# Exchanging the homes of the cross-attention buffers and the experts' output matrices in a decoder-layer kernel, with 16 identity products behind the last merge

## The chip, the cores and the metric

One core of a Trainium2 chip runs the whole program. The metric is the time of one execution on the device, in microseconds; the engines are TensorE (PE, weight loads PEld), VectorE (DVE), ScalarE (ACT), GpSimd (POOL) and SyncE (SP).

## The reference

One decoder layer on x of 4 x 1024 tokens by 256, in float32, with a layer norm after each of three parts:

```python
x = _layernorm(x + attn(x))          # 16 heads of 16, relative position bias
x = _layernorm(x + xattn(x, ctx))    # 77 context rows of 192 per batch, query rows masked
x = _layernorm(x + ffn(x))           # 8 experts, top 2 per token

# ffn
scores = softmax(xf @ Wg.T); expert_weights, expert_indices = top_k(scores, 2)
h1 = _lora_in(xf, W1, b1, A1, B1); h3 = _lora_in(xf, W3, b3, A3, B3)
y_e = _lora_out(silu(h1) * h3, W2, b2, A2, B2)
y = einsum('te,ted->td', gates, y_e)
```

Each expert matrix has a low-rank part of rank 16 (`A`, `B`). Merged with the matrix once, it costs nothing per token: W2 + B2 A2 is what "merging the output matrices" makes here.

## The kernel before, in words

The program is written out by hand for each engine: `@block.sync`, `@block.tensor`, `@block.scalar`, `@block.vector` and `@block.gpsimd` are five instruction streams, each in order, held together by semaphores only. A wait stops everything behind it on its engine. The order of the lines within a stream is the schedule.

There are three stages: self-attention, then `cross_block` (the output projection of self-attention, first norm, cross-attention, second norm, routing), then `experts`.

`cross_block` (line 1187) walks 8 chunks of 512 tokens (`NCH`, `CH`). For chunk n: GpSimd scales the attention output (`scale`), TensorE projects it in two halves (`project`, L1329), VectorE adds the residual and normalises, GpSimd keeps a copy for later (`keep_x1`, L1865), TensorE turns the rows (`turn_x1`, L1339), makes queries (`queries`, L1349), logits (`logits_of`, L1365), ScalarE exponentiates, TensorE makes outputs (`outputs`, L1377) and turns them back (`turn_outputs`, L1388), VectorE divides, adds and normalises (`divide` L1687, `normalise2` L1712). Then routing: TensorE turns the normalised rows (`turn_x2`, L1397), ScalarE copies them (`copy_x2`, L1580), TensorE makes gate products (`gate`, L1407) and turns them (`turn_gates`, L1414), VectorE takes the top two (`choose_experts`), TensorE ranks them by triangular products (`ranks`, L1061 to L1079), VectorE computes each row's place, and GpSimd scatters the rows into `sorted` (`scatter`, L1176). Chunks overlap: while chunk n+1 attends, chunk n is routed. Behind the last chunk VectorE makes tables of the 71 tiles (`make_tables`), with one product that spreads them over the partitions (L1525).

The tensor `big` is four regions of `WSIZE` = 8192 floats per partition. The first two hold the merged input matrices of the experts (`w1`, `w3`). The third is the home of the output matrices `w2` (`big_views`, line 1181), 1024 floats for each of 8 experts. The fourth is used by the experts stage as a ring of three weight sets (`w_now`, line 2398), 6144 floats. Until the experts need regions three and four, the cross buffers lie there, taken in order from `CrossSpace` (line 1202): before, the probabilities `pT_rows` (6144) and the attention outputs `oT` (2048) fill exactly region three; `oc`, `recb`, `x1`, `x1m`, `xT`, `qT`, `x2`, `x2T` (1024 each) fill region four.

The output matrices come in four loads of 1 MB, two experts each (`load_w2`, L1308, on SP's queue), in the order of `w2_pairs` (line 971). Each load waits for what still uses its place. The merge is eight units `low_rank2(u)` on TensorE: two experts, half of the matrix; two identity products of the matrix as it is (L1446, 512 columns each) and four low-rank products (L1452) add up in PSUM (`ps_l`), and ScalarE copies the sum back over the matrix (`copy_w2`, L1553). Unit u waits for the copy of unit u-2 (`late_copied`) and for its load (`f2_loaded` for loads 0 and 2, `w2_loaded` for loads 1 and 3). Before: units 0 and 1 stand ahead of the last chunk's `turn_x2`, units 2 and 3 behind the last `ranks`, units 4 to 7 behind the spreading product.

`experts` runs 71 tiles of 128 rows. GpSimd gathers a tile's rows (L2489; the first gather waits for all scatters), TensorE turns them (`turn_x`, L2535), ScalarE copies (L2575), TensorE multiplies by the input matrices (`hidden`, L2546) and, behind VectorE and ScalarE, by the output matrix (`out`, L2556); GpSimd adds the rows to the result by an indirect DMA (L2500), each behind the one before. SP loads the tile's input matrices from regions one and two into the ring (L2474); its third set waits for the first gather. TensorE's stream runs straight from the last `low_rank2` into `turn_x(0)`, `hidden(0)`, `turn_x(1)`, and then waits for all eight copies (`late_copied`).

Of the kernel before, what the change touches and what calls it, by code (L numbers as in the profile page):

```python
# [17 lines left out]
P = 128  # L18
B, S, D = 4, 1024, 256
T = B * S  # L20
H, HD = 16, 16
KT = D // P
# [6 lines left out]
CH = 512  # L29
# [940 lines left out]

def w2_pairs():

    return [(q, i, m) for q, i in ((1, 0), (0, 0), (0, 1), (1, 1)) for m in range(2)]


def routing_space(nc, ctx):
# [210 lines left out]
def cross_block(nc, io, cc, sa, ro, x2_all, big, stage, block):  # L1187


    with ExitStack() as ctx:  # L1190
# [8 lines left out]
        logits = ro["logits"]  # L1199
        views = big_views(big)  # L1200
        w13, w2 = (views["w1"], views["w3"]), views["w2"]
        space = CrossSpace(big[:, 2 * WSIZE:])
        pT_rows = space.take(P, GROUPS * HPG, CH)
        pT, oT = pT_rows[0:NK, :, :], space.take(P, HG, CH)
        oc = [cc["oc0"], space.take(P, KT, CH)]
        recb = [cc["recb0"], space.take(P, KT, CH)]
        x1 = [cc["x10"], space.take(P, TT, D)]
        x1m, xT, qT, x2, x2T = (space.take(P, *shape) for shape in ((TT, D), (KT, CH), (KT, CH), (TT, D), (KT, CH)))
        f13 = sa["f13"]
        late = CrossSpace(cc["late"])  # L1210
        f2, scratch = late.take(P, 2, 3 * D), late.take(P, 6 * D)
# [59 lines left out]
        def _(sp):  # L1271
# [10 lines left out]
            def keep_x2(c):  # L1282
                sp.wait_ge(normed2, TT * (c + 1))
                store_x2(sp, io, x2_all, c, ro["x2_stored"])
# [15 lines left out]
            def load_w2(n):  # L1300
                q, i, _ = w2_pairs()[2 * n]
                e = 4 * q + 2 * i
                sp.wait_ge(att_filled, ATT * (NCH - 1) + (HG - 2, HG - 1, HG, ATT)[n])
                if n == 2:
                    sp.wait_ge(f2_loaded, 32)
                elif n == 3:
                    sp.wait_ge(ro["w2_loaded"], 16)
                sp.dma_start(w2[:, e:e + 2, :, :], io["w2T"][e:e + 2].rearrange("e (k p) c -> p e k c", p=P)  # L1308
                             ).then_inc((f2_loaded, ro["w2_loaded"])[n % 2], 16)

            keep_x2(4)
            keep_x2(5)
            load_w2(0)
            keep_x2(6)
            for n in range(1, 4):
                load_w2(n)
            keep_x2(NCH - 1)
            sp.wait_ge(dummies_stored, 32)

# [1 line left out]
        def _(pe):  # L1321
# [70 lines left out]
            def turn_x2(n):  # L1392
                pe.wait_ge(normed2, TT * (n + 1))
                for k in range(KT):
                    wait_bank(pe, "x2T", n, k)
                    for t in range(TT):
                        last = nc.tensor.transpose(bank("x2T", n, k)[:, t * P:(t + 1) * P],  # L1397
                                                   x2_all[:, n * TT + t, k * P:(k + 1) * P], ident[:, :])
                    last.then_inc(misc_filled, 1)
# [11 lines left out]
            def turn_gates(n):  # L1411
                wait_drained(pe, "gate", n, 0)
                wait_bank(pe, "gateT", n, 0)
                nc.tensor.transpose(bank("gateT", n, 0)[:, 0:P], gate_rows[:, :], ident[:, :]).then_inc(misc_filled, 1)  # L1414
# [56 lines left out]
            for n in range(NCH):  # L1471
# [34 lines left out]
                if n + 1 < NCH:  # L1506
# [4 lines left out]
            ranks(NCH - 2)  # L1511
            low_rank2(0)
            low_rank2(1)
            turn_x2(NCH - 1)
            gate(NCH - 1)
            turn_gates(NCH - 1)
            pe.wait_ge(verdict, 1)
            wait_bank(pe, "verdict", NCH, 0)
            nc.tensor.matmul(bank("verdict", NCH, 0)[:, 0:2], ones[:, :], good[:, :],
                             start=True, stop=True).then_inc(misc_filled, 1)  # L1520
            ranks(NCH - 1)
            low_rank2(2)
            low_rank2(3)
            pe.wait_ge(verdict, 2)
            nc.tensor.matmul(bank("verdict", NCH, 0)[:, P:P + TABLES * NT], ones[0:NT, :], diagonal_of(scratch),  # L1525
                             start=True, stop=True).then_inc(misc_filled, 1)
            for u in range(4, 8):
                low_rank2(u)

        @block.scalar  # L1530
        def _(act):
# [82 lines left out]
                    exponentials(n + 1, 0)  # L1614
            exp_gap(NCH - 2)
            copy_w2(0)
            copy_x2(NCH - 1)
            exp_gap(NCH - 1)
            for u in range(1, 8):
                copy_w2(u)  # L1620

        @block.vector
# [1178 lines left out]
```

## Time and profile before

| what | value |
|---|---|
| time, median of 3 runs | 1249.92 us (1249.22, 1249.92, 1269.97) |
| the profiled execution | span 1263.9 us, first to last instruction; the page gives no other time of it |
| busy share of the span | PE 94%, PEld 54%, DVE 67%, ACT 63%, POOL 61% |
| mean granted TensorE clock | 0.982 of full |
| `cross_block`, chunk loop | about 620 to 792 us of the profile |
| first expert tile turned / its products | 836.76 / 838.33 us |

A row of a timeline gives start, duration, engine, line, operation, what is written and read with shapes, the count, and in brackets the idle time of the engine ahead of it with what ended it. A float32 product stands as two instructions: the eight of one L1397 row are four transposes. A window row gives its length, busy time of each engine, the granted TensorE clock (1.00 is 2.4 GHz, 0.50 is 1.2 GHz) and the share of the 16 DMA engines' time that packets took.

### The profile page before, as it was taken

What the parts mean: (1) busy time and instruction counts of PE and PEld (TensorE: products, weight loads), DVE (VectorE), ACT (ScalarE), POOL (GpSimd) and SP (SyncE); (2) the same over time, 40 slices, a digit from 0 to 9 for tenths busy, and PEclk for the clock granted to TensorE, in tenths of its full rate; (3) what the DMA queues carried; (4) which work ended last, traced back from release to release, by engine and by line L of the source; (5) the groups of instructions that cost most, each with busy time, mean ns of one, the idle gap of its engine ahead of it and who ended that gap; (6) DMA issues with size and microseconds to landing.
All of it is one profiled execution on the core that took longest, in us unless ns stands there. A gap on an engine that the chain in (4) does not pass through costs nothing.

```text
span 1263.9 us, 28342 instructions
## 1 busy us (share of the span) xinstructions
PE 1185.1 (94%) x10786; PEld 685.3 (54%) x10786; DVE 852.9 (67%) x1548; ACT 790.0 (63%) x952; POOL 773.2 (61%) x512
## 2 busy tenths in 40 slices
PE   7999999999999999999999898689999999999991
PEld 3554233333333333333444443369999999999981
DVE  4456998999899989998468787614445545554551
ACT  4556999999999999998566566122223333232221
POOL 2235788888788888777366977524445455445542
PEclk9999999999999999999999999789999999999996
DMA  7697855595559454462477953657787888887863
GB/s 240 221 339 249 250 89 88 86 273 89 80 97 259 78 77 77 82 131 80 126 182 175 220 175 125 221 210 235 231 256 248 267 263 245 277 263 238 254 198 66
DMA packets 134081, 232.53 MB, mean 184 GB/s; under 512 B 31466, under 2 KB 80399, under 8 KB 133623
## 3 DMA queue, kind: packets, MB, share of 16 engines
q1 hardware_dynamic: 108456, 184.09, 50.1%
q0 software_dynamic: 20864, 35.61, 14.6%
q10 hardware_dynamic: 4622, 10.96, 2.7%
q8 instruction: 90, 1.47, 0.5%
q14 instruction: 49, 0.39, 0.1%
HBM read 103.88 MB, written 52.79 MB: 124 GB/s over the span
## 4 chain that ended last, share of the span: by engine, by line
PE 65%; DVE 17%; issue 6%; DMA 5%; ACT 4%; POOL 2%; another core or an unknown queue 1%; ACTq 0%; SPq 0%; DVEq 0%; POOLq 0%
PE xp_ps_h L2546 18%; PE sa_sum L715 9%; PE sa_o L729 9%; PE xp_ps_y L2556 8%; DVE sa_probs L769 8%; PE qp_ps L319 4%; PE sa_factor L715 4%; DMA y_sum<-stage,xp_place_of 4%; PE qp_ps L346 2%; ACT sa_probs L795 2%; DVE sa_o_out L747 1%; PE cb_misc L1349 1%; PE xp_ps_x L2535 1%; PE cb_misc L1329 1%; PE cb_l L1365 1%
## 5 line engine op out<-in xcount | busy, mean ns | idle before, releaser
L769 DVE TENSOR_TENSOR sa_probs<-sa_sum,sa_strips 128x1024 f32<-128x1024 f32 x352 | 413.2, 1219 | 41.6 <-PE sa_sum L715 40.8
L819 POOL TENSOR_TENSOR sa_probs<-sa_probs,sa_factors 128x1024 f32<-128x1024 f32 x160 | 383.6, 2398 | 92.3 <-ACT sa_probs L789 92.3
L795 ACT ACTIVATE sa_probs<-sa_probs 128x1024 f32<-128x1024 f32 (+1 forms) x256 | 342.7, 1383 | 0.0
L2546 PE MATMUL xp_ps_h<-arena,big 128*128 128x128 f32 x2272 | 267.6, 276 | 5.0 <-ACT arena L2575 3.9
L2546 PEld LDWEIGHTS xp_ps_h<-arena,big 128*128 128x128 f32 x2272 | 265.8, 193 | 11.2 <-ACT arena L2575 5.8
L729 PE MATMUL sa_o<-sa_probs,sa_v 128*17 128x512 f32 x2048 | 264.8, 592 | 0.8 <-POOL sa_probs L819 0.6
L2500 POOL DMA_INDIRECT y_sum<-stage,xp_place_of x71 | 115.0, 1619 | 181.0 <-DMA y_sum<-stage,xp_place_of 56.7
L715 PE MATMUL sa_sum<-sa_qk 97*32 97x512 bf16 x2816 | 200.4, 380 | 11.7 <-DVE sa_probs L769 4.8
L715 PEld LDWEIGHTS sa_sum<-sa_qk 97*32 97x32 bf16 x2816 | 62.9, 95 | 228.7 <-DVE sa_probs L769 130.5
L789 ACT ACTIVATE sa_probs<-sa_factor 128x1024 f32<-128x1024 f32 x160 | 164.2, 1026 | 2.6 <-PE sa_factor L715 1.5
L2585 ACT ACTIVATE stage<-arena,xp_weight_of 128x256 f32<-128x256 f32 x71 | 36.1, 508 | 170.7 <-DVE arena L2636 85.0
L2556 PE MATMUL xp_ps_y<-big,arena 128*128 x568 | 134.5, 380 | 1.3 <-DVE arena L2627 1.3
L2556 PEld LDWEIGHTS xp_ps_y<-big,arena 128*128 128x128 f32 x568 | 102.4, 190 | 12.6 <-issue 1.7
L2489 POOL DMA_INDIRECT arena<-sorted,ro_row_of x71 | 72.9, 1027 | 42.7 <-issue 20.8
L715 PE MATMUL sa_factor<-sa_qk 97*32 97x512 bf16 x1280 | 97.6, 381 | 1.0 <-ACT sa_probs L789 0.7
L2615 DVE CAST xp_place_of<-arena 128x1 uint32<-128x1 f32 x71 | 10.9, 154 | 122.2 <-PE xp_ps_h L2546 100.9
L729 PEld LDWEIGHTS sa_o<-sa_probs,sa_v 128*17 128x17 f32 x2048 | 55.6, 98 | 58.1 <-ACT sa_probs L795 3.6
L586 POOL TENSOR_TENSOR qp_parts<-qp_rest,qp_parts 128x512 bf16<-128x512 f32 x32 | 38.1, 1199 | 79.0 <-ACT qp_parts L390 79.0
L1541 ACT ACTIVATE big<-cb_l,arena 77x1024 f32<-77x1024 f32 x64 | 68.2, 1107 | 29.0 <-PE cb_l L1365 21.6
L2618 DVE TENSOR_TENSOR arena<-xp_ps_h,arena 128x1024 f32<-128x1024 f32 x71 | 86.2, 1215 | 0.0
L2627 DVE TENSOR_TENSOR arena<-arena 128x512 f32<-128x512 f32 x71 | 49.3, 694 | 46.5 <-ACT arena L2579 44.2
L1176 POOL DMA_INDIRECT sorted<-x_all,ro_place_u x64 | 64.7, 1010 | 23.7 <-issue 21.1
(258 smaller groups left out, 1251.8 us busy)
## 6 DMA issues: line engine op xcount, KB each, us to landing
big<-big SPq DMA_DIRECT2D x142, 512.0 KB
sa_qk<-qstack SPq DMA_DIRECT2D x90, 128.0 KB
sa_qk<-kstack SPq DMA_DIRECT2D x90, 128.0 KB
sa_strips<-line SPq DMA_DIRECT2D x3, 3840.0 KB, 18.0
oT<-sa_o_out SPq DMA_DIRECT2D x32, 256.0 KB, 2.4
kstack<-qp_parts SPq DMA_DIRECT2D x48, 128.0 KB, 3.2
qstack<-qp_parts SPq DMA_DIRECT2D x48, 128.0 KB
sa_factors<-factor_line SPq DMA_DIRECT2D x3, 1920.0 KB, 22.1
```

Of the source, the lines that this page charges most:

```text
L715: last = nc.tensor.matmul(into[c * KEYS:(c + 1) * KEYS, a, :], k[m % 2][:, h, at:at + KEYS], q[m % 2][:, h, ih * CH:(ih + 1) * CH], start= ...
L729: last = nc.tensor.matmul(ps_o[n % 2][32 * h:32 * h + VW, :], v[m % 2][:, jt, VW * h:VW * (h + 1)], probs[s % RING][:, h, :], start=(jt == ...
L769: nc.vector.tensor_tensor(probs[s % RING][:, 2 * half:2 * half + 2, :], ps_sum[sums_before(s, half) % 2][:, :, :], strips[hg % 2][:, 2 * h ...
L789: nc.scalar.activation(probs[s % RING][:, 2:4, :], ps_factor[:, :, :], ACT.Exp, scale=0.25).then_inc(factor_exp, 1)
L795: nc.scalar.activation(probs[s % RING][:, 0:heads, :], probs[s % RING][:, 0:heads, :], ACT.Exp, scale=0.25).then_inc(exp_done, 1)
L819: nc.gpsimd.tensor_tensor(probs[s % RING][:, 2:4, :], probs[s % RING][:, 2:4, :], factors[hg % 2][:, :, c1 - CH:c1][:, :, ::-1], ALU.mult) ...
L1541: nc.scalar.activation(pT[:, first:first + 3:2, :], ps_l[use % 2][:NK, :, :], ACT.Exp, bias=neg_shift[:NK, 0:1], scale=HD ** -0.5).then_in ...
L2489: pool.indirect_dma_start(out=x[s % XRING][:, 0:ROW].bitcast(I32), out_offset=None, in_=io["sorted"], in_offset=bass.IndirectOffsetOnAxis( ...
L2500: pool.indirect_dma_start(out=io["y_sum"], out_offset=bass.IndirectOffsetOnAxis(place_of[:, s:s + 1], 0), in_=y[s % 2][:, :], in_offset=No ...
L2546: last = nc.tensor.matmul(ps_h[parity % 2][:, n, m * P:(m + 1) * P], w_now[s % WRING][:, n, k, m * P:(m + 1) * P], xT[parity % 2][:, k, :] ...
L2556: last = nc.tensor.matmul(ps_y[parity % 2][:, 0:D], g[parity % 2][:, k, :], w2[:, e, k, :], start=(k == 0), stop=(k == KH - 1))
L2618: nc.vector.tensor_tensor(h[i][:, :, :].rearrange("p n (m c) -> p (n m) c", c=P), ps_h[i][:, :, :].rearrange("p n (m c) -> p (n m) c", c=P ...
```

## The change

The cross buffers exchange places: region three now holds `oc`, `recb`, `x1`, `x1m`, `xT`, `qT` and `oT`; region four holds `pT_rows`, `x2` and `x2T`. The pairs are reordered, so that loads 0 to 3 fall on (`oc`, `recb`), (`x1`, `x1m`), (`xT`, `qT`) and `oT`, and each load's wait names the last use of these buffers. On SP's queue load 0 moves ahead of the store of chunk 5, loads 1 and 2 ahead of that of chunk 6, load 3 ahead of the last. On TensorE units 0 to 2 stand ahead of the last `turn_x2`, unit 3 behind the last `turn_gates`, units 4 to 6 behind the last `ranks`, unit 7 behind the spreading product; ScalarE's copies follow that order. Behind unit 7 TensorE makes 16 products of the identity with 256 columns of constants into a bank of `ps_att`, which nothing reads.

```diff
--- before.py
+++ after.py
@@ -970,7 +970,7 @@
 
 def w2_pairs():
 
-    return [(q, i, m) for q, i in ((1, 0), (0, 0), (0, 1), (1, 1)) for m in range(2)]
+    return [(q, i, m) for q, i in ((0, 0), (0, 1), (1, 0), (1, 1)) for m in range(2)]
 
 
 def routing_space(nc, ctx):
@@ -1199,13 +1199,16 @@
         logits = ro["logits"]
         views = big_views(big)
         w13, w2 = (views["w1"], views["w3"]), views["w2"]
-        space = CrossSpace(big[:, 2 * WSIZE:])
-        pT_rows = space.take(P, GROUPS * HPG, CH)
-        pT, oT = pT_rows[0:NK, :, :], space.take(P, HG, CH)
+        space = CrossSpace(big[:, 2 * WSIZE:3 * WSIZE])
         oc = [cc["oc0"], space.take(P, KT, CH)]
         recb = [cc["recb0"], space.take(P, KT, CH)]
         x1 = [cc["x10"], space.take(P, TT, D)]
-        x1m, xT, qT, x2, x2T = (space.take(P, *shape) for shape in ((TT, D), (KT, CH), (KT, CH), (TT, D), (KT, CH)))
+        x1m, xT, qT = (space.take(P, *shape) for shape in ((TT, D), (KT, CH), (KT, CH)))
+        oT = space.take(P, HG, CH)
+        space = CrossSpace(big[:, 3 * WSIZE:])
+        pT_rows = space.take(P, GROUPS * HPG, CH)
+        pT = pT_rows[0:NK, :, :]
+        x2, x2T = (space.take(P, *shape) for shape in ((TT, D), (KT, CH)))
         f13 = sa["f13"]
         late = CrossSpace(cc["late"])
         f2, scratch = late.take(P, 2, 3 * D), late.take(P, 6 * D)
@@ -1300,20 +1303,29 @@
             def load_w2(n):
                 q, i, _ = w2_pairs()[2 * n]
                 e = 4 * q + 2 * i
-                sp.wait_ge(att_filled, ATT * (NCH - 1) + (HG - 2, HG - 1, HG, ATT)[n])
-                if n == 2:
+                if n == 0:
+                    sp.wait_ge(scaled, NCH)
+                    wait_filled(sp, "project", NCH - 1, 1)
+                elif n == 1:
+                    sp.wait_ge(kept, TT * NCH)
+                    wait_filled(sp, "x1T", NCH - 1, KT - 1)
+                elif n == 2:
                     sp.wait_ge(f2_loaded, 32)
-                elif n == 3:
+                    wait_filled(sp, "q", NCH - 1, KT - 1)
+                    sp.wait_ge(l_filled, 2 * LOW + PAIRS * NCH)
+                else:
                     sp.wait_ge(ro["w2_loaded"], 16)
+                    sp.wait_ge(att_filled, ATT * NCH)
                 sp.dma_start(w2[:, e:e + 2, :, :], io["w2T"][e:e + 2].rearrange("e (k p) c -> p e k c", p=P)
                              ).then_inc((f2_loaded, ro["w2_loaded"])[n % 2], 16)
 
             keep_x2(4)
+            load_w2(0)
             keep_x2(5)
-            load_w2(0)
+            load_w2(1)
+            load_w2(2)
             keep_x2(6)
-            for n in range(1, 4):
-                load_w2(n)
+            load_w2(3)
             keep_x2(NCH - 1)
             sp.wait_ge(dummies_stored, 32)
 
@@ -1511,21 +1523,25 @@
             ranks(NCH - 2)
             low_rank2(0)
             low_rank2(1)
+            low_rank2(2)
             turn_x2(NCH - 1)
             gate(NCH - 1)
             turn_gates(NCH - 1)
+            low_rank2(3)
             pe.wait_ge(verdict, 1)
             wait_bank(pe, "verdict", NCH, 0)
             nc.tensor.matmul(bank("verdict", NCH, 0)[:, 0:2], ones[:, :], good[:, :],
                              start=True, stop=True).then_inc(misc_filled, 1)
             ranks(NCH - 1)
-            low_rank2(2)
-            low_rank2(3)
+            low_rank2(4)
+            low_rank2(5)
+            low_rank2(6)
             pe.wait_ge(verdict, 2)
             nc.tensor.matmul(bank("verdict", NCH, 0)[:, P:P + TABLES * NT], ones[0:NT, :], diagonal_of(scratch),
                              start=True, stop=True).then_inc(misc_filled, 1)
-            for u in range(4, 8):
-                low_rank2(u)
+            low_rank2(7)
+            for _ in range(16):
+                nc.tensor.matmul(ps_att[0][:, 0:2 * P], ident[:, :], cc["arena"][:, 0:2 * P], start=True, stop=True)
 
         @block.scalar
         def _(act):
@@ -1614,9 +1630,11 @@
                     exponentials(n + 1, 0)
             exp_gap(NCH - 2)
             copy_w2(0)
+            copy_w2(1)
+            copy_w2(2)
             copy_x2(NCH - 1)
             exp_gap(NCH - 1)
-            for u in range(1, 8):
+            for u in range(3, 8):
                 copy_w2(u)
 
         @block.vector
```

## Rows read from the trace of the kernel before

**Rows 1.** The first line of the page.

```profile
span 1263.9 us, 28342 instructions
```

**Rows 2.** The chain that ended last, 1050 to 1100 us: shares by line.

```profile
by line: PE xp_ps_h L2546 65.2%; PE xp_ps_y L2556 31.1%; PE xp_ps_x L2535 3.9%
```

**Rows 3.** TensorE's timeline at the first expert tiles: start, us, line, count, [idle before <-releaser].

```profile
836.76 0.41 PE L2535 MATMUL xp_ps_x<-arena 128*128 128x128 f32 x2 [0.63 <-issue]
...
838.33 5.46 PE L2546 MATMUL xp_ps_h<-arena,big 128*128 128x128 f32 x32 [1.16 <-ACT arena L2575]
...
844.54 3.81 PE L2546 MATMUL xp_ps_h<-arena,big 128*128 128x128 f32 x32 [0.52 <-issue]
...
848.40 1.89 PE L2556 MATMUL xp_ps_y<-big,arena 128*128 x8
```

**Rows 4.** TensorE's timeline, 780 to 822 us.

```profile
781.25 1.09 PE L1397 MATMUL cb_misc<-arena,x_all 128*128 128x128 f32 x8 [0.62 <-DVE x_all L1712]
...
782.28 1.10 PE L1365 MATMUL cb_l<-big,arena 32*77 32x512 f32 x8
...
791.09 0.66 PE L1388 MATMUL cb_att<-arena,big 128*128 128x128 f32 x4 [0.37 <-DVE big L1689]
...
791.72 1.96 PE L1446 MATMUL cb_l<-big,arena 128*128 128x512 f32 x4
...
802.58 1.97 PE L1397 MATMUL cb_misc<-arena,x_all 128*128 128x128 f32 x8 [4.86 <-DVE x_all L1712]
...
805.28 1.08 PE L1407 MATMUL cb_misc<-big,arena 128*32 128x128 f32 x16 [0.73 <-ACT big L1580]
...
810.90 0.21 PE L1061 MATMUL cb_misc<-ro_hot,ro_tri 128*128 128x64 bf16 x1 [2.62 <-DVE ro_hot L1021]
...
811.32 3.76 PE L1446 MATMUL cb_l<-big,arena 128*128 128x512 f32 x4
...
820.49 0.63 PE L1525 MATMUL cb_misc<-arena 71*128 71x213 f32 x2 [1.23 <-DVE arena L1150]
```

**Rows 5.** GpSimd's timeline, 740 to 872 us.

```profile
764.11 4.91 POOL L1865 TENSOR_SCALAR x_all<-big,cb_moments,cb_rstd 128x256 f32<-128x256 f32 x4
...
829.83 1.01 POOL L2489 DMA_INDIRECT arena<-sorted,ro_row_of  x1 [4.35 <-DMA sorted<-x_all,ro_place_u]
```

**Rows 6.** The timeline of SyncE's queue: DMA issues.

```profile
785.78 9.92 SPq L1308 DMA_DIRECT2D big<-w2T  x3
...
832.76 0.51 SPq L2474 DMA_DIRECT2D big<-big  x1
```

**Rows 7.** TensorE's timeline, 740 to 766 us.

```profile
755.01 1.99 PE L1329 MATMUL cb_misc<-arena,big 128*128 128x256 f32 x8
```

**Rows 8.** Windows: length, busy time by engine, PEclk, DMA share, GB/s.

```profile
689.70:714.20 24.50, 21.99 (x154) 10.91 (x158) 18.50 (x66) 14.24 (x20) 21.84 (x22) 1.00 0.88 223
...
736.40:757.00 20.60, 19.35 (x136) 9.90 (x129) 17.30 (x58) 13.51 (x19) 16.74 (x17) 1.00 0.36 130
...
757.00:777.60 20.60, 19.39 (x133) 8.15 (x134) 16.43 (x63) 14.02 (x21) 16.32 (x18) 1.00 0.23 80
```

**Rows 9.** The chain that ended last, 760 to 850 us, in order of time.

```profile
791.03 2.82 another core or an unknown queue
...
794.60 0.69 another core or an unknown queue
...
811.68 1.64 another core or an unknown queue
```

**Rows 10.** Windows of 2 us, columns as in rows 8.

```profile
792.00:794.00 2.00, 2.00 (x8) 0.75 (x8) 0.12 (x1) 0.00 (x0) 1.42 (x2) 1.00 1.06 385
...
802.00:804.00 2.00, 1.42 (x7) 1.42 (x8) 1.88 (x5) 0.27 (x1) 1.68 (x2) 0.50 0.25 84
...
838.00:840.00 2.00, 1.67 (x11) 1.67 (x12) 0.00 (x0) 0.28 (x1) 0.00 (x0) 0.80 0.05 16
```

**Rows 11.** ScalarE's timeline, 765 to 872 us.

```profile
795.50 1.02 ACT L1553 ACTIVATE big<-cb_l 128x1024 f32<-128x1024 f32 x1 [6.51 <-PE cb_l L1452]
```

## The prediction

> **What bounds the kernel now.** I read the page first, then the chain that ended last, then the timeline of each engine around the change, then the windows. The page gives a span of 1263.9 us [rows 1]; no other time of the profiled execution is shown. It lies between the three runs (1249.22, 1249.92, 1269.97), 14.0 us over their median. All working below is in the profile's own times; the difference that comes out is then put on the median.
>
> In the last stage, the experts, the chain is TensorE's alone: three lines of its own add up to the whole of the stretch from 1050 to 1100 us [rows 2]. Only the last tiles wait for DMAs. So what is gained or lost before the first tile's products is carried to the end nearly one for one, and the question is when TensorE turns the first tile and multiplies it: now at 836.76 and 838.33 us [rows 3].
>
> Two different things stand ahead of that. The tokens' path: the last chunk's normalised rows, their transposes at 802.58, the gate products at 805.28, the choice on VectorE, the ranks at 810.90, the tables, the product that spreads them at 820.49 [rows 4], the scatters, and the first gather at 829.83, which waited for them [rows 5]. SP's third weight load waits for that gather and is issued at 832.76 [rows 6], so the first tile's rows are there at about 832.7. And TensorE's own queue: six of the eight output-matrix units stand behind the ranks and run until 836.13 (836.76 less the 0.63 it idled [rows 3]). TensorE is late by 836.76 - 832.7 = 4.1 us: the queue ends last, the tokens' path second.
>
> **The change part by part.**
> *Buffers and loads.* The second matrix's place held the probabilities and the attention outputs, so its four 1 MB loads waited for the last chunk's outputs: three of them are issued between 785.78 and 795.7 [rows 6]. Now it holds buffers that die earlier. Load 0 waits for the last chunk's projection (755.01 + 1.99 = 757.0 [rows 7]) and its scaling, which precedes it; load 1 for the residual's copy (764.11 + 4.91 = 769.0 [rows 5]) and the transposes before it; load 2 for the last logits (782.28 + 1.10 = 783.4 [rows 4]); load 3 for the last turned outputs (791.09 + 0.66 = 791.75 [rows 4]) and for load 1. On SP's queue the stores of chunks 5, 6 and 7 pass behind loads 0, 2 and 3. The store of chunk 6 comes some 2 us later; nobody needs these stores before the experts' first scatter, which stands behind the first tile. The new waits are SP's; no other engine's queue stands behind them.
>
> What do the earlier loads cost the chunks that they now lie beside? Bound: of two chunks' periods, one at a DMA share of 0.88 took 24.5 us and one at 0.36 took 20.6 [rows 8]. From 0 to 3.9 us for each of the two chunks; chunk 6 has a share of 0.23 [rows 8] and one load adds about 0.2, so the nearest row is the one at 0.36, and I take 0.
>
> *The stall on VectorE.* TensorE's last output transposes end by their record at 791.75 [rows 4], yet VectorE stood 2.82 and then 0.69 us for something that the chain can't name [rows 9]; DMA was over-subscribed there, share 1.06 [rows 10], by loads 1 and 2. With them gone from that moment the 3.5 us should go, since load 3 is only issued when these transposes are done. Bounds: 0 to 3.5 us; I take 3.4. The Trainium skill, "Perfetto Trace Analysis" (Tensor Engine Instruction), says that the reported end of a matmul is an estimate and that its semaphore follows only when PSUM has taken all bytes. By that rule the lateness could be TensorE's own and stay: then the sum below is rival 1's. The trace bears out that the signal comes late, not why.
>
> *Three units in the gap.* A unit costs (797.72 - 791.72)/2 = 3.0 us: two run from 791.72 until the 4.86 us gap before 802.58 [rows 4]. Now a third, which needs load 1 only, stands before the last chunk's transposes: TensorE is busy until 800.75. Normalised rows ready 3.4 us earlier (799.1) then wait for it: what is late next is this unit, and of the 3.4 us 802.58 - 800.75 = 1.8 are left. But TensorE no longer idles so long: the transposes took 1.97 us where the granted clock was 0.50 [rows 4, 10] and 1.09 in the chunk before at full clock [rows 4]; the gate products took 1.08 at the same 0.50 clock and should take 0.6 by that ratio. ScalarE has two more copies of 1.02 us [rows 11] ahead of the transposes' copies; the second ends at 801.8, half a microsecond after the first transposes: +0.5. Start of the ranks: 810.90 - 1.8 - 0.9 - 0.5 + 0.5 = 808.2.
>
> *The fourth unit* stands between the gate's transpose and the ranks, where TensorE idled 2.62 us for VectorE's choice [rows 4]; with 3.0 us it overhangs by some 0.1 after the other delays: ranks at 808.3, 2.6 us earlier. At half clock it would take 5 (its identity part alone took 3.76 at 811.32, against 1.96 at 791.72 [rows 4]; I take the rest at 1.3) and eat 2 of the 2.6.
>
> *The tail.* Units 4 to 6 follow the ranks, 808.9 to 817.9. The spreading product needs VectorE's tables, ready at 820.49 - 2.6 = 817.9 [rows 4]: no wait on either side; until 818.6. Unit 7 until 821.6. The 16 identity products: four 128x128 by 256 products took 1.89 us [rows 3], so 16 take 7.6: until 829.2. They wait for nobody, and their bank has no reader.
>
> *The first tile.* Scatters and gather move with the ranks: rows there at 832.7 - 2.6 = 830.1, behind the identity products (829.2). So TensorE turns the first tile at 830.1 instead of 836.76: 6.6 us. The identity products cost nothing as long as the gather ends after them; each microsecond by which they end later than 830.1 is lost. The first tile's products took 5.46 us, the second's 3.81 [rows 3]; the granted clock in the first ones' first 2 us was 0.80 on average [rows 10], a change to the half level within them. That 1.65 may come back as well. The gap between the identity products and the first tile, 0.9 us and then 1.16 for a copy [rows 3], is about that which now precedes the products (0.63 and 1.16), so I count nothing for it.
>
> Sum: -6.6 us, 1257.3 in the profile's terms, 1249.92 - 6.6 = **1243.3 us** on the median.
>
> **The rivals.**
> 1. *The late signals stay.* VectorE's rows are ready at 802.5 as now. For it: the same lateness shows again behind the ranks, 1.64 us [rows 9], where no second-matrix load was left; against it: the DMA share at the stall is just what the change alters. Then the transposes start at 802.58 and the gain is the clock's, 0.9 + 0.5, less the fourth unit's 0.3 overhang: ranks 1.1 earlier, rows there at 831.6, 5.1 gained; with the clock at half, the fourth unit ends 3 us after the old ranks, rows there at 835.8, 1.0 gained. Middle: -3, 1247.
> 2. *The clock holds.* The identity products keep TensorE at 2.4 GHz into the first tile (-1.65), and the 1.64 us behind the ranks go too [rows 9]. For it: TensorE is then busy without a break from the ranks on; against it: gaps of the same size now stand ahead of the first tile, behind units that ran without a long break, and its clock did fall [rows 3, 10]. -6.6 - 1.65 = -8.3, to -9.9 with both: about 1240.5. The Trainium skill, "TensorE: Matmul & The Clock Gate" (Part 1), says that the default is the throttled clock and activity releases it; by that rule it is this rival that comes, and -8.3 the sum; the trace agrees as far as the clock was at half right after the long idle before 802.58 and full in the units before it [rows 10].
> 3. *The loads slow the chunks: slower.* Loads 0 and 1 land in chunks 6 and 7, whose chain hands over between TensorE, ScalarE and VectorE every microsecond. At the dearest row, 3.9 us a chunk [rows 8], 7.8 against 6.6: +1.2; with the 3.5 us moved to load 3's time as well, +4.7. 1251 to 1254.6. It decides from 6.6 us on. For it: the 24.5 us chunk; against it: other reasons can lie in that chunk, which also scatters rows.
> 4. *No gain: the identity products are the new bound.* If they run at half clock they take 15.1 us and end at 836.7, where TensorE now begins: 1249.9. Against it: they follow a unit without a gap.
>
> **How the numbers follow.** Forecast 0.40, rival 1 0.23, rival 2 0.20, rival 3 0.10, rival 4 0.07. The range reaches from rival 2's end, 1240, less 4 us for what these rows can't size, to rival 3's end: 1236 to 1254. A change of 2% is 25 us, about what a measurement of this kernel can tell from none; no case comes near it from above or below, so within 2% has 0.96; 0.01 is left for faster, and 0.03 for slower, if the earlier loads hold up more than these rows show.
>
> **What would show it.** Right: load 0 near 757, load 1 near 769; no unnamed wait of VectorE's after the last output transposes; three units, then transposes at 801 lasting 1.1 us; ranks near 808.3; identity products of 0.47 us each, ended before the first tile is turned near 830. Wrong: ranks no earlier than 810 (rival 1); chunks 6 and 7 longer than 20.6 us (rival 3); the tile's rows there while identity products still run (rival 4). If the first tile is turned 6 us earlier and the end moves less, it was the experts' scatters that bound.

## The result and the profile after

The changed kernel takes 1264.04 us (median of 20 runs, 1246.96 to 1270.43), the kernel before 1254.06 in the same comparison (20 runs, 1244.91 to 1269.97). The ratio is 1.0062, 95% interval [1.0036, 1.0087]: slower by 0.6%, some 7.8 us, where 6.6 us of gain were forecast. The ratio leaves out the longest executions of each kernel (the two medians, of all runs, lie 10.0 us apart), and both first profiles are of long ones: after's execution took 1268.21 us, and before's span is 1263.9 [rows 1].

The page of after begins with the span, and its part 4 with the chain that ended last, by engine and by line:

```profile
span 1266.4 us, 28408 instructions
...
PE 50%; DMA 17%; DVE 15%; issue 7%; POOL 5%; ACT 5%; SPq 0%; ACTq 0%; DVEq 0%; POOLq 0%
DMA y_sum<-stage,xp_place_of 15%; PE xp_ps_h L2564 10%; PE sa_sum L715 9%; PE sa_o L729 9%; DVE sa_probs L769 8%; PE sa_factor L715 4%; PE qp_ps L319 4%; PE xp_ps_y L2574 4%; ACT sa_probs L795 2%; POOL sorted L1176 1%; PE qp_ps L346 1%; ACT stage L2603 1%; DVE sa_o_out L747 1%; PE cb_misc L1361 1%; PE cb_misc L1341 1%
```

The scatters of the experts' rows (`y_sum`), which the prediction had off the path, are now the largest single line of the chain. Look first at the seam, which the prediction was about. SP's queue in after, then TensorE's timeline; they answer to [rows 6] and [rows 3, 4]:

```profile
758.26 0.39 SPq L1319 DMA_DIRECT2D big<-w2T  x1
...
769.90 14.86 SPq L1319 DMA_DIRECT2D big<-w2T  x2
...
792.97 0.38 SPq L1319 DMA_DIRECT2D big<-w2T  x1
```

```profile
790.95 1.94 PE L1400 MATMUL cb_att<-arena,big 128*128 128x128 f32 x8 [1.28 <-DVE big L1707]
...
802.34 1.10 PE L1409 MATMUL cb_misc<-arena,x_all 128*128 128x128 f32 x8
804.56 0.64 PE L1419 MATMUL cb_misc<-big,arena 128*32 128x128 f32 x16 [1.12 <-ACT big L1596]
...
809.23 0.19 PE L1061 MATMUL cb_misc<-ro_hot,ro_tri 128*128 128x64 bf16 x1
...
821.79 7.17 PE L1544 MATMUL cb_att<-arena 128*128 128x256 f32 x32
830.21 0.41 PE L2553 MATMUL xp_ps_x<-arena 128*128 128x128 f32 x2 [1.24 <-DMA arena<-sorted,ro_row_of]
831.09 5.59 PE L2564 MATMUL xp_ps_h<-arena,big 128*128 128x128 f32 x32 [0.47 <-ACT arena L2593]
837.42 3.81 PE L2564 MATMUL xp_ps_h<-arena,big 128*128 128x128 f32 x32 [0.52 <-issue]
```

Nearly every number stands where it was forecast: loads at 758.3 and 769.9 (757, 769), transposes at 802.3 lasting 1.10 (801, 1.1), gate products 0.64 (0.6), ranks 809.2 (808.3), identity products 821.8 to 829.0 (821.6 to 829.2), the first tile turned at 830.21 (830.1). Set against [rows 3], after is 6.55 us ahead here. Part of this agreement is chance: two kernels of the experiments below with the same instructions up to here, ring3_after and e4_plain_scatter, turned their first tile at 826.72 and 827.44 in their profiled executions. At the end nothing of the 6.55 us is left. The last tile's turn and the last scatter in after:

```profile
1230.92 0.38 PE L2553 MATMUL xp_ps_x<-arena 128*128 128x128 f32 x2
```

```profile
1249.64 1.55 POOL L2518 DMA_INDIRECT y_sum<-stage,xp_place_of  x1 [3.06 <-DMA y_sum<-stage,xp_place_of]
```

From the first turn to the last scatter it is 1249.64 - 830.21 = 419.4 us. This stretch is the measure used below.

Where it goes, between 1050 and 1100 us, where [rows 2] had TensorE alone. The chain of after, by line:

```profile
by line: DMA y_sum<-stage,xp_place_of 74.8%; PE xp_ps_h L2564 14.8%; issue 6.6%; ACT stage L2603 6.2%; PE xp_ps_y L2574 3.5%; ACT arena L2593 0.6%; PE xp_ps_x L2553 0.4%; DVE xp_weight_of L2640 0.4%; DVE stage L2634 0.4%; DVE xp_place_of L2
```

And how a landing comes to hold TensorE: ScalarE's timeline of after, 1049 to 1070 us, then TensorE's for the same moments:

```profile
1049.83 0.51 ACT L2603 ACTIVATE stage<-arena,xp_weight_of 128x256 f32<-128x256 f32 x1 [5.20 <-DMA y_sum<-stage,xp_place_of]
1050.25 0.36 ACT L2593 ACTIVATE arena<-xp_ps_x 128x256 f32<-128x256 f32 x1
...
1067.87 0.51 ACT L2603 ACTIVATE stage<-arena,xp_weight_of 128x256 f32<-128x256 f32 x1 [5.37 <-DMA y_sum<-stage,xp_place_of]
1069.27 0.36 ACT L2593 ACTIVATE arena<-xp_ps_x 128x256 f32<-128x256 f32 x1
```

```profile
1050.66 3.84 PE L2564 MATMUL xp_ps_h<-arena,big 128*128 128x128 f32 x32 [0.67 <-ACT arena L2593]
...
1069.68 5.47 PE L2564 MATMUL xp_ps_h<-arena,big 128*128 128x128 f32 x32 [1.86 <-ACT arena L2593]
```

There are two staging tiles. ScalarE's weighting of tile s (`weigh_out`, L2603) waits until scatter s-2 has landed, and behind it on ScalarE's queue stands the copy of a later tile's turned rows (L2593), which TensorE needs. At 1069.68 TensorE had idled 1.86 us, and the products after that took 5.47 us where 3.73 to 3.84 is usual: the granted clock was 0.68 from 1069.6 to 1072 us, and 1.00 from 1066 to 1069. A late landing costs its wait, and here some 1.6 us more by the clock. ScalarE's waits in after, 830 to 1230 us (total, times, longest):

```profile
ACT stage L2603 <- DMA y_sum<-stage,xp_place_of: 161.1, 41, 5.4
```

In the first profile of before the same wait came 18 times, 70.3 us, each time after 1100 us, behind the stretch of [rows 2]. So the experts' stage lost what the seam won, and more. The two questions for the experiments: why the scatters are late, and what the seam's gain was worth.

### The profile page after: what moved, and what is told of

Same layout as the page of the kernel before. It is cut to its first block, busy times and chain, and to the rows that moved or that the text cites. A ratio compares the mean times of both kernels' runs of the same rounds, so it can differ in the third digit from the quotient of the medians.

```text
span 1266.4 us, 28408 instructions
## 1 busy us (share of the span) xinstructions
PE 1193.6 (94%) x10818; PEld 690.6 (55%) x10818; DVE 852.4 (67%) x1548; ACT 786.0 (62%) x952; POOL 773.1 (61%) x512
## 4 chain that ended last, share of the span: by engine, by line
PE 50%; DMA 17%; DVE 15%; issue 7%; POOL 5%; ACT 5%; SPq 0%; ACTq 0%; DVEq 0%; POOLq 0%
DMA y_sum<-stage,xp_place_of 15%; PE xp_ps_h L2564 10%; PE sa_sum L715 9%; PE sa_o L729 9%; DVE sa_probs L769 8%; PE sa_factor L715 4%; PE qp_ps L319 4%; PE xp_ps_y L2574 4%; ACT sa_probs L795 2%; POOL sorted L1176 1%; PE qp_ps L346 1%; ACT stage L2603 1%; DVE sa_o_out L747 1%; PE cb_misc L1361 1%; PE cb_misc L1341 1%
## 5 line engine op out<-in xcount | busy, mean ns | idle before, releaser
L2564 PE MATMUL xp_ps_h<-arena,big 128*128 128x128 f32 x2272 | 270.8, 278 | 9.0 <-ACT arena L2593 8.1
L2603 ACT ACTIVATE stage<-arena,xp_weight_of 128x256 f32<-128x256 f32 x71 | 36.1, 508 | 220.9 <-DMA y_sum<-stage,xp_place_of 170.5
L2574 PE MATMUL xp_ps_y<-big,arena 128*128 x568 | 134.5, 380 | 1.3 <-DVE arena L2645 1.3
```

Of the source, the lines that this page charges most:

```text
L2564: last = nc.tensor.matmul(ps_h[parity % 2][:, n, m * P:(m + 1) * P], w_now[s % WRING][:, n, k, m * P:(m + 1) * P], xT[parity % 2][:, k, :] ...
L2574: last = nc.tensor.matmul(ps_y[parity % 2][:, 0:D], g[parity % 2][:, k, :], w2[:, e, k, :], start=(k == 0), stop=(k == KH - 1))
```

## The experiments

In the diffs, lines are cut to what differs. Each ratio is against the kernel before, run on the same chip.

**The identity products: none, in the old order, and twice as many.**

```diff
# e1_no_products (the changed kernel)
-            for _ in range(16):
-                nc.tensor.matmul(ps_att[0][:, 0:2 * P], ident[:, :], cc["arena"][:, 0:2 * P], start=True, stop=True)
# e2_before_products (the kernel before, behind its last low_rank2)
+            for _ in range(16):
+                nc.tensor.matmul(ps_att[0][:, 0:2 * P], ident[:, :], cc["arena"][:, 0:2 * P], start=True, stop=True)
# e3_products32 (the changed kernel)
-            for _ in range(16):
+            for _ in range(32):
```

> The changed kernel without the 16 identity products; nothing of the result is left out. In the trace of the changed kernel the first tile is turned at 830.2 us, 6.6 earlier than before, 1.2 us after the products had ended, and the time is still about 8 us longer. Theory S (the experts' scatters bound: each waits for the one before, and landing plus some 0.75 us between them exceeds TensorE's 5.52 us a tile): the first tile is turned at 830 again and the time stays with the changed kernel, 1.004 to 1.009 of before. Theory I (the identity products do the harm, by the phase in which they leave TensorE and its clock): the lead of 6.6 us comes through, 0.993 to 0.997 of before.

> The kernel before with the 16 identity products behind its last unit; nothing of the result is left out. They take 7.2 us there and TensorE's queue ends last, so the first tile is turned near 843.5 instead of 836.8. Theory S: the scatters start 6.7 us later and go no faster: 1.005 of before, by the shift alone. Theory I (the products harm the stage behind them): the shift and the 8 to 14 us that the changed kernel lost in the experts as well: 1.011 to 1.016.

> The changed kernel with 32 identity products in place of 16; nothing of the result is left out. They end near 836.2, so the first tile is turned where the kernel before turns it, with all else as changed. Theory S with a fixed length of the chain of scatters: 6 us later than the changed kernel, 1.011 of before. Theory P (where in time the experts start decides how scatters and weight loads meet): as before, 0.998 to 1.002. Theory I: 1.011 or more.

Measured: e1 1.0018 [0.9984, 1.0052], e2 1.0110 [1.0068, 1.0153], e3 1.0173 [1.0134, 1.0213]. e1 came between the ranges of its two theories and decides for neither. Without the products the rest of the change is worth nothing that can be measured, and the products make either layout slower. In e1 the first tile comes at 827.27, and TensorE had idled 9.14 us for it:

```profile
827.27 0.66 PE L2551 MATMUL xp_ps_x<-arena 128*128 128x128 f32 x2 [9.14 <-DMA arena<-sorted,ro_row_of]
```

So TensorE's queue did get shorter by the change, but the tokens' path (scatters into `sorted`, gather) sets the first tile.

**The experts' scatters without the addition.** This leaves out the sum over a token's two experts and the residual; rows are only stored.

```diff
# e4_plain_scatter (changed kernel), e5_before_plain (kernel before)
-                 in_=y[s % 2][:, :], in_offset=None, compute_op=ALU.add)
+                 in_=y[s % 2][:, :], in_offset=None)
```

> The changed kernel with the experts' scatters writing their rows plainly instead of adding them to the rows in memory: the sum over a token's two experts and the residual are left out. Theory S: a landing that takes a microsecond less (median 4.9 in the changed kernel) takes the chain of scatters off the path; TensorE's 5.52 us a tile rule and the lead comes through: 1243 us or less, 0.995 of before or less, with tiles evenly 5.52 us apart to the last. Theory T (something else in the experts stage became slower, TensorE or the weight loads): the time stays within 4 us of the changed kernel, 1.003 to 1.009.

> The kernel before with the experts' scatters writing plainly instead of adding: the sum over a token's two experts and the residual are left out. The partner of the changed kernel with plain scatters, which measured 0.9939 of before. Theory S (scatters bound, the change itself works as its steps say): with the scatters off the path the lead of 6.6 us separates the two, so this one comes at 0.998 to 1.001. Theory T (the change gains nothing ahead of the experts in unprofiled runs): the same as its partner, 0.992 to 0.996.

Measured: 0.9939 [0.9915, 0.9963] and 0.9940 [0.9909, 0.9971], with no wait of ScalarE for a scatter in either profile. Two things follow. With the scatters off the path the products no longer show (1.0062 to 0.9939 for after). And the two layouts are then equal, though a lead of 6.6 us at the first tile would be 0.5%. e5, the order of before, turned its first tile early:

```profile
828.02 0.41 PE L2535 MATMUL xp_ps_x<-arena 128*128 128x128 f32 x2 [1.25 <-DMA arena<-sorted,ro_row_of]
828.90 3.84 PE L2546 MATMUL xp_ps_h<-arena,big 128*128 128x128 f32 x32 [0.47 <-ACT arena L2575]
```

**Are the scatters late because of the experts' weight loads?** Here these loads start later in each tile, in the changed kernel without products.

```diff
# e6_loads_later
-                     sp.wait_ge(h_ready, s - WRING + 1)
+                     sp.wait_ge(g_done, s - WRING + 1)
```

> The changed kernel without identity products, and in the experts SP issues a tile's weight loads when VectorE has finished the gated rows of the tile three before, some 3 us later in the tile's 5.52 us than at the end of its first products; nothing of the result is left out. Theory S with contention (the scatter's landing is long because it falls together with the weight loads, 3.9 us where it fell clear of them and 5 to 6 where not): landings near 4, no delays of the turns, the lead comes through: 0.990 to 0.996 of before. Theory S without it (landing doesn't depend on the loads' place): 1.000 to 1.004, as without products alone.

Measured: 1.0006 [0.9976, 1.0037], and ScalarE's waits for scatters rose from 4 (9.6 us, e1) to 27 (76.5 us). No gain: that theory found no support here. The waits also show that the scatters' lateness hangs on more than TensorE's instructions: e6 has as many of these as e1.

**The second profile of before.**

> The kernel before, unchanged, for a second profile of it and for the width of such a comparison. Ratio 1.000 within 0.998 to 1.002 by every theory. Theory S (the late signals and the half clock in the profiled execution of before were that execution's own): no unnamed wait of VectorE after the last output transposes, the last chunk's transposes near 799.5 us, the first tile turned at 828 to 831 us, 6 to 8 us earlier than in the first profile. Rival (they belong to the layout of before): the wait of 2.8 us is there again and the first tile is turned near 836.

Measured: 1.0017 [0.9982, 1.0051]; its profiled execution took 1247.97 us. TensorE's timeline answers to [rows 3, 4]:

```profile
798.03 1.45 PE L1397 MATMUL cb_misc<-arena,x_all 128*128 128x128 f32 x8 [1.40 <-DVE x_all L1712]
...
805.41 0.21 PE L1061 MATMUL cb_misc<-ro_hot,ro_tri 128*128 128x64 bf16 x1 [2.69 <-DVE ro_hot L1021]
...
824.54 1.13 PE L1452 MATMUL cb_l<-arena 32*128 32x256 f32 x8
827.01 0.41 PE L2535 MATMUL xp_ps_x<-arena 128*128 128x128 f32 x2 [1.34 <-DMA arena<-sorted,ro_row_of]
827.89 3.84 PE L2546 MATMUL xp_ps_h<-arena,big 128*128 128x128 f32 x32 [0.47 <-ACT arena L2575]
```

The kernel before turns its first tile at 827.01, not 836.76. The unnamed waits [rows 9] are not in its chain, the transposes stand at 798.0, and even in the old order TensorE waited 1.34 us for the gather. The chain shows what sets the first tile (two of its pieces, 785 to 832 us):

```profile
817.36 5.45 DMA sorted<-x_all,ro_place_u
...
823.63 2.94 DMA arena<-sorted,ro_row_of
```

**How many instructions, not what they cost.** The 16 products stand in the profile as 32 multiplications and 32 weight loads, 64 instructions of TensorE. The DMA view of after, 850 to 1200 us, has a queue for instructions:

```profile
q8 instruction: 23, 0.38, 0.5%
```

23 packets of 0.38/23 = 0.0165 MB, one every 350/23 = 15.2 us, which is 2.8 tiles of 5.52 us (the usual distance from turn to turn). A tile has 84 instructions of TensorE in the profile, so some 230 go to a packet. That is an estimate, and the reason why this queue is taken to be TensorE's. The Trainium skill, "Runtime: NRT & Kernel Launch" (Instruction fetch mechanics), says that instructions are refilled in blocks of 16 KiB, 256 instructions, over a DMA queue of the sequencer's own, and that crossing a block is mostly hidden. The packets agree in size; whether it is hidden was the question. Theory F: extra instructions ahead move the later fetches against the tiles, and a chain as tight as the scatters' feels it. Then only their number counts, modulo 256, and neither their length nor their place. Tiny products (32 rows of weights, 2 columns) add the number without the time.

```diff
# t16_small, t32_small, t64_small, t80_small (changed kernel; 16, 32, 64, 80)
-                nc.tensor.matmul(ps_att[0][:, 0:2 * P], ident[:, :], cc["arena"][:, 0:2 * P], start=True, stop=True)
+                nc.tensor.matmul(ps_att[0][0:32, 0:2], ident[:, 0:32], cc["arena"][:, 0:2], start=True, stop=True)
# b16_early (kernel before, ahead of the first unit of low_rank, at about 597 us)
+                    for _ in range(16):
+                        nc.tensor.matmul(low_bank(0, 0)[0:32, 0:2], f13[0][0:32, 0, 0:32], f13[0][0:32, 0, D:D + 2],
+                                         start=True, stop=True)
```

> The changed kernel with its 16 identity products cut to 32 rows by 2 columns: the same number of TensorE instructions, but next to no time in the array; nothing of the result is left out. Theory F (the count of TensorE's instructions ahead of the experts sets where its instruction fetches, one 16 KB packet about every 15 us, meet the scatters): as slow as the changed kernel, 1.004 to 1.010, with the first tile turned near 830. Theory I (the array's work or its clock before the first tile does the harm): as without the products, 0.998 to 1.005. Theory R (chance of each run alone): the same as without the products.

> As the one with 16 small products, with 64 of them: four instructions each, so one whole 16 KB block of 256 more TensorE instructions than the changed kernel without products, and a start of the experts that is not later than the gather. Theory F: fetches and scatters meet as without products, 0.998 to 1.005, below the one with 16. Theory I: the same as the one with 16. A theory of mere instruction count, not of place in the block: slower than the one with 16.

> The kernel before with 16 small products (32 rows, 2 columns; 64 instructions of TensorE) at its first low-rank unit, hundreds of us ahead of the place where the change puts its products. Buffers, loads and units stand as before; the products are overwritten. Theory F (the number of TensorE's instructions ahead sets where its instruction fetches fall between the experts' tiles and scatters): slower like the 16 small products behind the last unit, 1.003 to 1.009, with turn delays of tiles from about 50 on and the first tile no more than 1 us later. Rival (the place or the order of loads and units makes the change slow): 0.998 to 1.002.

> The changed kernel with 80 small products in place of its 16: 320 instructions of TensorE, which is 64 more than one block of 256. Theory F: the fetches fall as with 16 small products, 1.003 to 1.009, and the tile-by-tile lag of the scatters is that of the 16 small products, not that of the 64. Rival (more small products ahead of the first tile only give the scatters a rest): 0.998 to 1.002, as with 64.

> The changed kernel with 32 small products: 128 instructions, half a block. Theory F names no size here, but a third pattern of the scatters' lag, that of neither the 16 nor the 64 small products, and a ratio anywhere from 0.998 to 1.010. Rival (the number of instructions does not matter, the two ratios of 16 and 64 differ by chance): 1.001 to 1.006, and one of the two patterns again.

Measured, with the kernels above sorted in (first turn to last scatter is worked out from each timeline, ScalarE's waits are the row as quoted above, 830 to 1230 us; both of these columns come from one profiled execution each):

| kernel | extra TensorE instructions | ratio, interval | first turn to last scatter, us | ScalarE's waits for scatters |
|---|---|---|---|---|
| before, first profile | 0 | | 410.3 | 18, 70.3 us |
| b_again | 0 | 1.0017 [0.9982, 1.0051] | 402.4 | 4, 9.8 us |
| e1_no_products | 0 | 1.0018 [0.9984, 1.0052] | 404.3 | 4, 9.6 us |
| t64_small | 256 | 1.0012 [0.9976, 1.0049] | 401.7 | none |
| t16_small | 64 | 1.0059 [1.0023, 1.0094] | 410.5 | 27, 99.2 us |
| after | 64 | 1.0062 [1.0036, 1.0087] | 419.4 | 41, 161.1 us |
| b16_early | 64 | 1.0074 [1.0041, 1.0108] | 416.2 | 42, 166.9 us |
| e2_before_products | 64 | 1.0110 [1.0068, 1.0153] | 412.3 | 32, 122.9 us |
| t80_small | 320 | 1.0090 [1.0052, 1.0128] | 415.0 | 34, 134.5 us |
| t32_small | 128 | 1.0131 [1.0083, 1.0178] | 421.0 | 41, 163.4 us |
| e3_products32 | 128 | 1.0173 [1.0134, 1.0213] | 417.2 | 25, 101.0 us |

Over many runs the number decides. 0 and 256 instructions cost nothing that can be measured, 64 and 320 cost 0.6 to 0.9% where they take no time on the path, 128 cost 1.3% (its interval overlaps that of 320). 64 tiny products are four times as many as 16 and free. Placed some 225 us earlier, in the old layout, 16 tiny ones cost the same within the intervals.

The traces show it more sharply than the times: how long after its turn is a tile's scatter issued? For the 33rd tile (picked afterwards, as one where the scatters of b_again are on time), in after, then in t64_small:

```profile
1006.62 0.38 PE L2553 MATMUL xp_ps_x<-arena 128*128 128x128 f32 x2
...
1032.87 1.58 POOL L2518 DMA_INDIRECT y_sum<-stage,xp_place_of  x1 [3.99 <-ACT stage L2603]
```

```profile
1004.08 0.38 PE L2553 MATMUL xp_ps_x<-arena 128*128 128x128 f32 x2
...
1021.95 1.58 POOL L2518 DMA_INDIRECT y_sum<-stage,xp_place_of  x1 [2.67 <-DMA y_sum<-stage,xp_place_of]
```

That is 26.25 and 17.87 us. It is 17.80 to 17.89 us in all four profiles of the table with 0 or 256 extra instructions, the first of before among them, 20.96 to 26.25 us in the five with 64 or 320, and 27.0 us in the two with 128. But the number does not fix each execution: the first profile of before ran late further on, with no extra instruction, and one of after's 20 runs took 1246.96 us.

Where the length seems to count is e2 and e3: e2 is 0.5% over t16_small (their intervals overlap), and there the products end at 837.6 us and hold up the first tile (838.18). Two expectations missed: t32_small, which was to come below 1.010, and b16_early's first tile. It stood at 835.93, but its profiled execution was 6.8 us over its median and shows granted clocks of 0.79 to 0.87 from 770 to 830 us. t64_small's chain in the stretch of [rows 2], with no scatter in it:

```profile
by line: PE xp_ps_h L2564 64.3%; PE xp_ps_y L2574 32.0%; PE xp_ps_x L2553 3.9%
```

**Does a late scatter reach TensorE through the ring of two?** Three staging tiles in place of two (`y[s % 3]` where they are written and where they are scattered); the scatters stay one behind the other.

```diff
# ring3_after, ring3_before, ring3_t32 (t32_small), ring3_e1 (e1_no_products)
-        y = [stage[:, i * D:(i + 1) * D] for i in range(2)]
+        y = [stage[:, i * D:(i + 1) * D] for i in range(3)]
...
-                if s >= 2:
-                    act.wait_ge(y_stored[s % 2], 16 * (s // 2))
+                if s >= 3:
+                    act.wait_ge(y_stored[(s - 3) % 2], 16 * ((s - 3) // 2 + 1))
```

> The changed kernel with three staging tiles for the scatters in place of two: ScalarE's weighting of tile s waits for the landing of scatter s-3, not s-2; the scatters stay one behind the other. Theory W (late scatters reach TensorE only through the ring of two, and three give 5.5 us more room): ratio 0.996 to 1.002, ScalarE's waits for the scatters' landings under 40 us in the experts (161 before), last scatter less than 408 us after the first turned tile (419.4). Rival V (the chain of scatters, landing plus 0.75 us, is longer than a tile's 5.52 us and bounds by itself): 1.004 to 1.009, with the lag of the scatters past 27 us and the waits back from tile 40 on.

> The kernel before with three staging tiles. Theory W: 0.993 to 1.000, since some executions of it also show such waits, and its undisturbed ones hardly do. Rival V: 0.998 to 1.002, no different from before.

> The slowest count so far (32 small products, 1.0131) with three staging tiles. Theory W: most of it goes, 0.998 to 1.005. Rival V: 1.008 to 1.014, as with two.

> The changed kernel without its identity products, with three staging tiles. Theory W: 0.993 to 1.000, and the same as the kernel before with three within 0.004, because the first tile comes no earlier than in an undisturbed execution of before. Rival V: 0.998 to 1.004. If the exchange of the buffers is worth something after all, it shows here as a ratio below that of ring3_before by over 0.004.

Measured: ring3_after 1.0017 [0.9981, 1.0054], from the first turn to the last scatter 1235.46 - 826.72 = 408.7 us (just over the 408 of the expectation), and no wait of ScalarE for a scatter is left; ring3_t32 1.0053 [1.0023, 1.0082], also just over its range, with 4 such waits (41 with two tiles); ring3_before 0.9968 [0.9938, 0.9998], the only one with the addition kept that is below before, by a hair. ring3_e1, 1.0031 [0.9998, 1.0065], missed its range; it had hardly a wait to lose, and its profiled first tile came at 830.99, 3.7 us later than e1's. Within the new layout most of the loss goes with the ring: from e1 to after it was 0.0044, from ring3_e1 to ring3_after it is -0.0014; from e1 to t32_small 0.0113, from ring3_e1 to ring3_t32 0.0022. So the ring is the way by which most of it comes. The part left in ring3_t32 is probably the serial chain itself: with three tiles the scatters fall back to some 30 us behind their tile's turn and then still hold it. One thing does not fit: with three tiles the new layout without products (ring3_e1) is 0.6% over the old one (ring3_before), where at most 0.4% was expected; with two tiles, e1 and b_again, the two are equal. Why stays open.

## Why the prediction was wrong, step by step

*Buffers and loads*: right. The loads came as early as said, and with two staging tiles what they cost is below what can be measured: e1 has them, and stands at 1.0018.

*The stall on VectorE*: failed as a step. It does go in after, but it also goes in before: b_again has no unnamed wait. It belonged to the one profiled execution, as did the 1.64 us behind the ranks. The profile was 14.0 us over the median, and the prediction put a difference made inside it on the median. That was the first wrong step: its 6.6 us were mostly the profiled execution's own. A high DMA share is not enough to make it: in b_again the same loads stood beside the same transposes, with a share of 1.06 from 790 to 792 us and 1.08 in the 2 us after that, and VectorE went on without it. What made it stays open.

*What bounds the kernel now*: "TensorE is late by 4.1 us: the queue ends last, the tokens' path second". In b_again the tokens' path ends last, by 1.34 us. *Three units in the gap* and *The fourth unit* were sized right but did not touch that path: the ranks are at 805.41 in b_again and at 805.50 in e1.

*The tail* and *The first tile*: the times came out (829.0 and 830.21). The clause "the identity products cost nothing as long as the gather ends after them" is right for their time: after and t16_small, with 7.17 and 1.17 us of products, have the same ratio. It is wrong for their number. The step priced instructions by how long they run; these 64 cost 0.4 to 0.7% (1.0062 less e1's 1.0018; t16_small less t64_small; b16_early) by being 64 more.

*"What is gained before the first tile's products is carried to the end nearly one for one"*: failed. It was read from one window [rows 2], and the 18 waits for scatters of that same profile lie behind it. The scatters' chain has hardly any room: each is issued some 0.8 us after the one before has landed. Six pieces of after's chain, 1025 to 1075 us, show it (1073.62 to 1074.41):

```profile
1068.58 5.05 DMA y_sum<-stage,xp_place_of
1073.62 0.03 issue
1073.65 0.04 POOLq L2517
1073.69 0.52 issue
1074.22 0.19 issue
1074.41 5.55 DMA y_sum<-stage,xp_place_of
```

The DMA views give the median from issue to landing, first of after, then of b_again:

```profile
y_sum<-stage,xp_place_of POOLq DMA_INDIRECT x71, 4.9
```

```profile
y_sum<-stage,xp_place_of POOLq DMA_INDIRECT x71, 4.5
```

With 0.8 that makes 5.7 and 5.3 us a tile, on either side of the 5.52 that TensorE needs. The closing sentence of the prediction ("it was the experts' scatters that bound") named this case, but none of its four rivals gave it a price or a chance.

Rival 1 is out: no late signal was left in after. Rival 2 is out: with products until 829.0 the granted clock still fell to 0.63 and 0.51 in the first tile's products, which took 5.59 us; in b_again, with idling of 1.34 and 0.47 us ahead of them, they took 3.84. So that term came or went with the execution, without any identity products. The windows of after:

```profile
822.00:829.00 7.00, 6.96 (x32) 5.79 (x31) 0.00 (x0) 0.93 (x1) 1.73 (x3) 1.00 0.80 304
829.00:831.00 2.00, 0.41 (x2) 0.20 (x2) 0.00 (x0) 0.34 (x1) 1.58 (x2) 1.00 0.48 137
831.00:833.00 2.00, 1.91 (x10) 1.91 (x11) 0.00 (x0) 0.04 (x1) 0.95 (x1) 0.63 0.69 195
833.00:835.00 2.00, 2.00 (x11) 1.84 (x10) 0.00 (x0) 0.00 (x0) 0.00 (x0) 0.51 1.02 414
```

Rival 3 had the side but not the mechanism: the loads beside chunks 6 and 7 cost nothing measurable (ranks at 805.50 in e1, 805.41 in b_again). Rival 4 had the products as the bound by their time, and that came only in e2 and e3.

What stays open: whether it is the fetches, and how a fetch would make a scatter late. Sorted by whether the middle of one of the instruction queue's packets falls into it, after's intervals between scatter issues are 6.15 us on average with one (25 of 70) and 5.54 without; in t64_small they are 6.01 and 5.22, in b_again 6.02 and 5.28. But a long interval catches a packet more easily, and the slow kernel shows no more of it than the two fast ones. Shown is that the number of instructions matters. That it returns with every 256 rests on two pairs (0 and 256, 64 and 320), and anything else that shifts with the length of TensorE's program would fit them as well.

## What to carry to other kernels

Read the time of the profiled execution before its rows: where it lies well over the median, a stall in it may be its own, and a second profile of the same kernel tells for the price of one run. Where a serial DMA chain runs within a few per cent of the bounding engine, price its slack (here landing plus 0.8 against 5.52 us a tile) before carrying any gain past it, and give its ring one more buffer. Do not take padding instructions as free because they run beside a wait: vary their number as well as their length.

## What was not expected of the hardware

The number of TensorE's instructions ahead of a stage changed the kernel's time by up to 1.3%, though the 128 tiny ones of t32_small run for 2.19 us in all, beside a wait, and 256 cost nothing. A scatter that adds held the pipeline where a plain one, otherwise the same, did not: 0.994 of the time in both layouts.
